# Mask sum and row maximum of one attention head in one VectorE pass, in place of one wide sum and two wide maxima

## The chip, the cores and the metric

The kernel runs on one core of a Trainium2 chip. The metric is the device time of one execution in microseconds (us). The kernel before took 636.31 us, the median of three runs (634.92 to 637.1).

## The reference

64 graphs of 128 nodes with 384 features go through one layer of masked attention with 12 heads of 32 features, a residual and a normalization. Cut to what matters:

```
q = split_heads(x @ Wq + bq)            # 64 graphs, 12 heads, 128 x 32
k = split_heads(x @ Wk + bk)
v = split_heads(x @ Wv + bv)
scores = einsum('bhqd,bhkd->bhqk', q, k) / sqrt(32)
scores = scores + beta * adj            # adj: 128 x 128 of a graph, the same for its 12 heads
scores = where(adj > 0, scores, -9e15)
probs = softmax(scores, axis=-1)
out = einsum('bhqk,bhkd->bhqd', probs, v)
result = layernorm(x + out)             # over the 384 features, eps 1e-5
```

## The kernel before

The work is a pipeline over 32 pairs of graphs. `p` is the pair and `s` (0 or 1) the graph in it. One call of `slot(p, par, s)` on each engine is a stage; `s == 0` is called the even slot here and `s == 1` the odd slot. The order of the work is written out by hand, per engine, in `slot`, and semaphores hold the engines together; pairs 2 to 29 run in a hardware loop of two pairs per turn. `graph_exists(p, s, back)` says whether the graph `back` stages earlier exists.

TensorE projects q, k and v of a pair (`project`, units 0 to 7, each nine matmuls of split-precision passes into one of two banks of `ps_proj`), makes the 12 score tiles of 128 x 128 of a graph (`scores`, L229, into the four banks of `ps_score`, three heads to a bank), transposes the 12 tiles of probabilities of the graph before it back into the same banks (`turn_probs`, L251), multiplies them with v (`attend`, L269, into `ps_attT`) and turns the result back (`turn_back`, L240). In a slot its order is: scores of one chunk, a projection unit, the other scores, `turn_back`, two units, `turn_probs`, a unit, `attend`.

`ps_score` is used twice in a slot. `scores` fills it, VectorE has to read it out, then `turn_probs` overwrites it with transposed probabilities, which ScalarE (first two banks, L370) and VectorE (last two banks, `copy_probsT`, L485) copy to SBUF, and only then the next `scores` may write. The semaphore `logits_ready` guards the second of these steps; `turned_a` and `turned_b` report the two halves of `turn_probs`.

VectorE adds the mask of the graph to all 12 heads in one instruction of 1536 columns (`make_logits`, L469) and takes the negated row maxima in two reductions of 768 columns, six heads each (`make_max`, L476). In the even slot its order is: scale the attention of an earlier graph (L498, L503), normalize another (L518), copy v of the pair's first graph (L492), `make_logits`, `statistics` (L510), copy v of the second graph (L492), `make_max` of half 0, `copy_probsT`, `bn_aggr` (L544), `make_max` of half 1, `make_mask` for the next pair (L454 to L458). In the odd slot it is: scale, normalize, `split_x` of a later pair (L446, L448), `make_logits`, `statistics`, `make_max` of half 0, `copy_probsT`, `bn_aggr`, `make_max` of half 1. TensorE's projection unit 1, which stands behind `turn_probs` in the even slot, waits for the second copy of v (`v_copied`).

ScalarE takes the exponential of each head with the negated maximum as bias and the sum of the row as a second output (`exps`, L350), and waits for `max_ready` at head 0 and at head 6. Five heads of a graph are done in its own slot and seven in the next. ScalarE also copies q and k out of `ps_proj`. GpSimd adds the residual and makes the reciprocal standard deviation (L577 to L599).

Of the kernel before, what the change touches and what calls it, by code (L numbers as in the profile page):

```python
# [31 lines left out]
ACT = mybir.ActivationFunctionType  # L32
ALU = mybir.AluOpType
AX_X = mybir.AxisListType.X

MASKED = -9000000000000000.0
EPS = 1e-5


def graph_attention(nc, xT, x, adj, wq, wk, wv, bq, bk, bv, beta, identity, out):  # L40
    B, N, D = x.shape
    P = 128
    H = 12
    HD = D // H
    C = D // P
    J = H // C
# [5 lines left out]
    with ExitStack() as ctx:  # L52
        def sb(name, shape, dt=F32):
            return ctx.enter_context(nc.sbuf_tensor(name, shape, dt))

        def sem(name):
            return ctx.enter_context(nc.semaphore(name))
# [22 lines left out]
        mask_neg = sb("mask_neg", [P, 2, N])  # L80
        mask_pos = sb("mask_pos", [P, 2, N])
        mask = [sb(f"mask{i}", [P, 2, N]) for i in range(2)]
        logits = [sb(f"logits{i}", [P, J, C, N]) for i in range(2)]
        neg_max = [sb(f"neg_max{i}", [P, H]) for i in range(2)]
        probs = [sb(f"probs{i}", [P, J, C, N]) for i in range(2)]
        row_sum = [sb(f"row_sum{i}", [P, J, C]) for i in range(4)]
# [14 lines left out]
        ps_score = ctx.enter_context(nc.psum_tensor("ps_score", [P, J, 512], F32))  # L101
# [26 lines left out]
        qk_copied = sem("qk_copied")  # L128
        v_copied = sem("v_copied")

        max_ready = sem("max_ready")
        probs_ready = sem("probs_ready")

        scores_done = sem("scores_done")
        logits_ready = sem("logits_ready")
        turned_a = sem("turned_a")
        turned_b = sem("turned_b")
        probsT_a = sem("probsT_a")
# [13 lines left out]
        def graph_exists(p, s, back):  # L152

            return not isinstance(p, int) or 0 <= 2 * p + s - back < B

        def pair_exists(p):
            return not isinstance(p, int) or p < PAIRS
# [57 lines left out]
        def _(pe):  # L215
            def scores(p, par, s, chunks):

                if chunks[0] == 0:
                    if graph_exists(p, s, 2):
                        pe.wait_ge(probsT_a, 2 * p + s - 1)  # L220
                        pe.wait_ge(probsT_b, 2 * p + s - 1)
                    elif graph_exists(p, s, 1):
                        pe.wait_ge(logits_ready, 2 * p + s)
                for c in chunks:
                    if s == 0:
                        pe.wait_ge(qk_copied, 6 * p + 4 + c)
                    for j in range(J):
                        rows = slice(HD * j, HD * j + HD)
                        mm = pe.matmul(ps_score[:, j, c * N:(c + 1) * N], qT[par][rows, c, s * N:(s + 1) * N],  # L229
                                       kT[par][rows, c, s * N:(s + 1) * N], start=True, stop=True)  # L230
                if chunks[-1] == C - 1:
                    mm.then_inc(scores_done, 1)
# [9 lines left out]

            def turn_probs(p, s):

                if graph_exists(p, s, 0):
                    pe.wait_ge(logits_ready, 2 * p + s + 1)
                for j in range(J):
                    if j % (J // 2) == 0:
                        pe.wait_ge(probs_ready, 4 * p + 2 * s - 1 + j // (J // 2))
                    for c in range(C):  # L250
                        mm = pe.transpose(ps_score[:, j, c * N:(c + 1) * N], probs[1 - s][:, j, c, :], ident[:])  # L251
                    if j == J // 2 - 1:
                        mm.then_inc(turned_a, 1)
                mm.then_inc(turned_b, 1)
# [83 lines left out]
        def _(act):  # L338
            def exps(p, par, s, back, first, last):

                t = (s + back) % 2
                if first == 0:
                    act.wait_ge(max_ready, 4 * p + 2 * (s - back) + 1)
                    if graph_exists(p, s, back + 2):
                        act.wait_ge(turned_b, 2 * p + s - back - 1)
                for i in range(first, last):
                    if i == H // 2:
                        act.wait_ge(max_ready, 4 * p + 2 * (s - back) + 2)
                    j, c = i // C, i % C
                    e = act.activation(probs[t][:, j, c, :], logits[t][:, j, c, :], ACT.Exp,  # L350
                                       bias=neg_max[t][:, i:i + 1],
                                       accum_out=row_sum[(2 * par + s - back) % 4][:, j, c:c + 1])
                    if i in (H // 2 - 1, H - 1):
                        e.then_inc(probs_ready, 1)
# [78 lines left out]
        def _(dve):  # L433
# [17 lines left out]
            def make_mask(p, par, n):  # L451

                dve.wait_ge(adj_loaded[par], 16 * n)
                dve.tensor_scalar(mask_neg[:], adj_raw[par][:], 0.0, MASKED, ALU.is_le, ALU.mult)  # L454
                dve.tensor_scalar(mask_pos[:], adj_raw[par][:], 0.0, beta_col[:], ALU.max, ALU.mult)\  # L455
# [4 lines left out]
            def make_logits(p, par, s):  # L460

                b = 2 * p + s
                dve.wait_ge(scores_done, b + 1)
                if s == 0:
                    dve.wait_ge(mask_ready, p + 1)
                if graph_exists(p, s, 2):
                    dve.wait_ge(probs_ready, 4 * p + 2 * s - 2)
                of_graph = mask[par][:, s, :].unsqueeze(1).unsqueeze(1).broadcast_to([P, J, C, N])
                dve.tensor_tensor(logits[s][:], ps_score[:, :, 0:D].rearrange("p j (c n) -> p j c n", c=C),  # L469
                                  of_graph, ALU.add).then_inc(logits_ready, 1)  # L470

            def make_max(p, s, half):

                dve.wait_ge(logits_ready, 2 * p + s + 1)
                rows = slice(half * J // 2, (half + 1) * J // 2)
                dve.tensor_reduce(neg_max[s][:, half * H // 2:(half + 1) * H // 2],  # L476
                                  logits[s][:, rows].rearrange("p j c n -> p (j c) n"), AX_X, ALU.max,
                                  negate=True).then_inc(max_ready, 1)

            def copy_probsT(p, s):  # L480

# [26 lines left out]
            def statistics(p, s):  # L508
                dve.wait_ge(y_ready, 2 * p + s - 2)
                dve.bn_stats(stats[:], y[1 - s][:]).then_inc(stats_ready, 1)  # L510

            def normalize(p, par, s, stored):

                n = 2 * p + s - 3
                dve.wait_ge(rstd_ready, n)
                if s == 0 and stored is not None:
                    dve.wait_ge(out_stored[par], 16 * stored)
                dve.tensor_scalar(normed[par][:, s, :], y[s][:], mean_var[s][:, 0:1], rstd[s][:, 0:1],  # L518
                                  ALU.subtract, ALU.mult).then_inc(normed_ready, 1)

            def slot(p, par, s, quad):
                if graph_exists(p, s, 3):
                    scale_attended(p, par, s)
                if graph_exists(p, s, 4):
                    stored = quad - 1 if not isinstance(p, int) or p >= 4 else None
                    normalize(p, par, s, stored)
                if s == 0 and pair_exists(p):
                    copy_v(p, par, 0)
                if s == 1 and pair_exists(p + 2):
                    split_x(p + 2, par, quad + 2)  # L530
                if graph_exists(p, s, 0):
                    make_logits(p, par, s)
                if graph_exists(p, s, 3):
                    statistics(p, s)
                if s == 0 and pair_exists(p):
                    copy_v(p, par, 1)
                if graph_exists(p, s, 0):
                    make_max(p, s, 0)
                if graph_exists(p, s, 3):
                    dve.wait_ge(stats_ready, 2 * p + s - 2)  # L540
                if graph_exists(p, s, 0) and graph_exists(p, s, 1):
                    copy_probsT(p, s)
                if graph_exists(p, s, 3):
                    dve.bn_aggr(mean_var[1 - s][:], stats[:]).then_inc(meanvar_ready, 1)  # L544
                if not graph_exists(p, s, 0) and graph_exists(p, s, 1):
                    copy_probsT(p, s)
                if graph_exists(p, s, 0):
                    make_max(p, s, 1)
                if s == 0 and pair_exists(p + 1):
                    make_mask(p + 1, 1 - par, quad + 1 + par)  # L550

# [19 lines left out]
        def _(pool):  # L571
# [38 lines left out]
            pool.dma_start(beta_col[:], beta.to_broadcast([P, 1])).then_inc(const_loaded, 16)  # L610
            pool.memset(eps[:], EPS)
            pool.memset(power[:], -0.5).then_inc(power_ready, 1)
# [44 lines left out]
```

## Time and profile before

| | value |
|---|---|
| median of three runs | 636.31 us (634.92 to 637.1) |
| span of the profiled execution | 634.2 us |
| TensorE matmul busy | 583.5 us, 92% |
| VectorE busy | 549.5 us, 87% |
| ScalarE busy | 467.8 us, 74% |
| GpSimd busy | 176.7 us, 28% |
| TensorE clock granted over the span | 0.987 of full speed |

The span goes from the first to the last instruction of one profiled execution. That execution's own time is not listed apart from its span; the span lies 2.1 us under the median of the runs and 0.7 us under the fastest of them. Busy shares count an instruction from its reported start to its reported end; on VectorE and ScalarE the next instruction starts some 0.09 us before the end of the one ahead of it, so what an instruction takes from its engine is read from start to start.

### The profile page before, as it was taken

The page shows a single profiled execution, that of the slowest core. Times are in us where ns is not written, and L with a number is a line of the kernel's source. Part 1 is how long each engine was busy: PE and PEld are TensorE (multiplying, and loading weights), DVE is VectorE, ACT ScalarE, POOL GpSimd, SP SyncE. Part 2 cuts the span into 40 slices and gives each one's busy share as a digit, 9 for nine tenths or more (in the row PEclk, how much of TensorE's full clock was granted, in tenths as well). Part 3 has the DMA queues.
Part 4 walks back from the last instruction along what each step waited for, and adds up shares of the span by engine and source line. Part 5 has one row for each costly group of instructions (what it writes and reads, how often), then busy time and mean ns, then how long its engine had stood idle before and what let it go on. Part 6 is the DMA issues. An engine that isn't in the chain of part 4 may idle for free.

```text
span 634.2 us, 18239 instructions
## 1 busy us (share of the span) xinstructions
PE 583.5 (92%) x6336; PEld 525.1 (83%) x6336; DVE 549.5 (87%) x809; ACT 467.8 (74%) x1868; POOL 176.7 (28%) x233
## 2 busy tenths in 40 slices
PE   5899999999999999999999999999999999999983
PEld 5788888889888889888889888889888889888962
DVE  4878898998898998898998898998898998898884
ACT  4587778777778777778777778777778777778772
POOL 1103233133233133233133233133233133233233
PEclk9999999999999999999999999999999999999985
DMA  7300222210222210222210222210222220211101
GB/s 245 117 18 18 84 84 83 83 62 21 83 83 83 83 58 24 83 83 83 83 59 23 83 83 83 83 59 24 83 83 83 83 63 20 83 58 51 52 26 50
DMA packets 32415, 44.18 MB, mean 70 GB/s; under 512 B 2320, under 2 KB 28304, under 8 KB 32400
## 3 DMA queue, kind: packets, MB, share of 16 engines
q1 hardware_dynamic: 32304, 43.98, 21.7%
q8 instruction: 9, 0.15, 0.1%
q14 instruction: 6, 0.05, 0.0%
q0 software_dynamic: 96, 0.00, 0.0%
HBM read 31.40 MB, written 12.58 MB: 69 GB/s over the span
## 4 chain that ended last, share of the span: by engine, by line
PE 51%; DVE 31%; issue 13%; ACT 2%; DMA 1%; DVEq 1%; SPq 0%; POOL 0%; POOLq 0%
PE ps_proj L293 17%; PE ps_proj L290 11%; PE ps_score L251 8%; DVE logits L469 8%; DVE neg_max L476 8%; PE ps_attT L269 6%; PE ps_score L229 6%; DVE xT_hi L446 6%; DVE probsT L485 3%; PE ps_att L240 3%; DVE normed L518 2%; DVE mask_pos L455 1%; DVE inv_sum L498 1%; ACT probs L350 1%; DMA w_raw<-in_wk 1%
## 5 line engine op out<-in xcount | busy, mean ns | idle before, releaser
L350 ACT ACTIVATE probs<-logits,neg_max 128x128 f32<-128x128 f32 x768 | 298.9, 393 | 0.1
L290 PE MATMUL ps_proj<-xT_hi,w_hi 128*128 128x256 f32 x576 | 173.6, 301 | 6.5 <-DVE w_lo L438 5.8
L290 PE MATMUL ps_proj<-xT_hi,w_lo 128*128 128x256 f32 x576 | 162.6, 282 | 0.0
L290 PE MATMUL ps_proj<-xT_lo,w_hi 128*128 128x256 f32 x576 | 162.5, 282 | 0.0
L350 ACT ACTIVATION_READ_ACCUMULATOR probs<-logits,neg_max 128x1 f32 x768 | 146.7, 191 | 0.0
L251 PE MATMUL ps_score<-ident,probs 128*128 128x128 f32 x768 | 97.4, 277 | 33.0 <-DVE logits L469 30.6
L469 DVE TENSOR_TENSOR logits<-ps_score,mask 128x1536 f32<-128x1536 f32 x64 | 112.3, 1754 | 8.3 <-PE ps_score L229 7.8
L476 DVE TENSOR_REDUCE neg_max<-logits 128x6 f32<-128x768 f32 x128 | 119.0, 931 | 0.0
L290 PEld LDWEIGHTS ps_proj<-xT_hi,w_hi 128*128 128x128 f32 x576 | 109.2, 190 | 10.8 <-DVE xT_lo L448 5.7
L251 PEld LDWEIGHTS ps_score<-ident,probs 128*128 128x128 f32 x768 | 84.7, 141 | 39.7 <-issue 34.2
L595 POOL TENSOR_TENSOR var_eps<-mean_var,eps 128x1 f32<-128x1 f32 x64 | 12.1, 190 | 354.0 <-DVE mean_var L544 354.0
L290 PEld LDWEIGHTS ps_proj<-xT_hi,w_lo 128*128 128x128 f32 x576 | 109.5, 190 | 0.0
L290 PEld LDWEIGHTS ps_proj<-xT_lo,w_hi 128*128 128x128 f32 x576 | 109.4, 190 | 0.0
L362 ACT ACTIVATE qT<-ps_proj,bqs_col 128x256 f32<-128x256 f32 x96 | 45.0, 470 | 74.2 <-PE ps_proj L290 71.0
L485 DVE COPY probsT<-ps_score 128x768 f32<-128x768 f32 x64 | 61.3, 958 | 41.7 <-issue 37.4
L588 POOL TENSOR_TENSOR y<-attended,x_bv 128x384 f32<-128x384 f32 x64 | 70.9, 1109 | 80.9 <-DVE attended L503 80.9
L370 ACT COPY probsT<-ps_score 128x768 f32<-128x768 f32 x64 | 51.2, 800 | 46.6 <-PE ps_score L251 45.3
L229 PE MATMUL ps_score<-kT,qT 32*128 32x128 f32 x1536 | 78.4, 304 | 0.0
L229 PEld LDWEIGHTS ps_score<-kT,qT 32*128 32x128 f32 x1536 | 54.2, 184 | 24.7 <-issue 20.3
L269 PE MATMUL ps_attT<-probsT,v 128*32 128x128 f32 x1536 | 74.4, 281 | 0.3 <-ACT probsT L370 0.2
L293 PE MATMUL ps_proj<-w_hi,xT_hi 128*128 128x384 f32 x192 | 71.0, 370 | 2.7 <-DVE w_lo L438 2.7
L293 PE MATMUL ps_proj<-w_lo,xT_hi 128*128 128x384 f32 x192 | 64.9, 338 | 0.0
(36 smaller groups left out, 763.6 us busy)
## 6 DMA issues: line engine op xcount, KB each, us to landing
xT_raw<-in_xT SPq DMA_DIRECT2D x32, 384.0 KB, 3.7
x_nat<-in_x SPq DMA_DIRECT2D x32, 384.0 KB, 3.4
out<-normed SPq DMA_DIRECT2D x32, 384.0 KB, 2.7
adj_raw<-in_adj SPq DMA_DIRECT2D x32, 128.0 KB, 3.2
w_raw<-in_wq SPq DMA_DIRECT2D x3, 192.0 KB, 3.7
w_raw<-in_wk SPq DMA_DIRECT2D x3, 192.0 KB, 6.3
w_raw<-in_wv SPq DMA_DIRECT2D x3, 192.0 KB, 6.4
bv_row<-in_bv SPq DMA_DIRECT2D x1, 192.0 KB, 5.6
```

What stands on the lines that cost most here:

```text
L229: mm = pe.matmul(ps_score[:, j, c * N:(c + 1) * N], qT[par][rows, c, s * N:(s + 1) * N], kT[par][rows, c, s * N:(s + 1) * N], start=True, ...
L251: mm = pe.transpose(ps_score[:, j, c * N:(c + 1) * N], probs[1 - s][:, j, c, :], ident[:])
L269: mm = pe.matmul(ps_attT[HD * j:HD * j + HD, c * N:(c + 1) * N], v_of[:, 1 - s, h * HD:(h + 1) * HD], probsT[1 - s][:, j, c, :], start=Tru ...
L290: mm = pe.matmul(ps_proj[:, u % 2, 0:W2], w_half[:, u // C, c, m * P:(m + 1) * P], x_half[par][:, c, :], start=(n == 0), stop=(n == 3 * C ...
L293: mm = pe.matmul(ps_proj[:, u % 2, 0:D], x_half[par][:, c, (u - 6) * N:(u - 5) * N], w_half[:, 2, c, :], start=(n == 0), stop=(n == 3 * C ...
L350: e = act.activation(probs[t][:, j, c, :], logits[t][:, j, c, :], ACT.Exp, bias=neg_max[t][:, i:i + 1], accum_out=row_sum[(2 * par + s - b ...
L362: act.activation(dst[par][:, u % C, :], ps_proj[:, u % 2, 0:W2], ACT.Identity, bias=bias[:, u % C:u % C + 1], scale=scale).then_inc(qk_cop ...
L370: act.copy(probsT[1 - s][:, 0:J // 2].rearrange("p j c n -> p j (c n)"), ps_score[:, 0:J // 2, 0:D]).then_inc(probsT_a, 1)
L469: dve.tensor_tensor(logits[s][:], ps_score[:, :, 0:D].rearrange("p j (c n) -> p j c n", c=C), of_graph, ALU.add).then_inc(logits_ready, 1)
L476: dve.tensor_reduce(neg_max[s][:, half * H // 2:(half + 1) * H // 2], logits[s][:, rows].rearrange("p j c n -> p (j c) n"), AX_X, ALU.max, ...
L485: dve.tensor_copy(probsT[1 - s][:, J // 2:J].rearrange("p j c n -> p j (c n)"), ps_score[:, J // 2:J, 0:D]).then_inc(probsT_b, 1)
L588: pool.tensor_tensor(y[1 - s][:], attended[:], x_of[:, 1 - s, :], ALU.add).then_inc(y_ready, 1)
```

## The change

For each graph the one wide sum (`make_logits`) and the two reductions (`make_max`) go. In their place stand twelve calls of `tensor_tensor_reduce` on 128 columns, one per head: each reads the score tile from PSUM and the mask, writes -(score + mask) to `neg_logits` and the minimum of that row, which is the negated maximum, to a column of `neg_max`. ScalarE takes the exponential with scale -1. `max_ready` is raised after head 6 and after head 12. `logits_ready` goes; TensorE's `turn_probs` waits for `max_ready` of the first half ahead of its first six transposes and of the second half ahead of the last six.

```diff
-                of_graph = mask[par][:, s, :].unsqueeze(1).unsqueeze(1).broadcast_to([P, J, C, N])
-                dve.tensor_tensor(logits[s][:], ps_score[:, :, 0:D].rearrange("p j (c n) -> p j c n", c=C),
-                                  of_graph, ALU.add).then_inc(logits_ready, 1)
-
-            def make_max(p, s, half):
-
-                dve.wait_ge(logits_ready, 2 * p + s + 1)
-                rows = slice(half * J // 2, (half + 1) * J // 2)
-                dve.tensor_reduce(neg_max[s][:, half * H // 2:(half + 1) * H // 2],
-                                  logits[s][:, rows].rearrange("p j c n -> p (j c) n"), AX_X, ALU.max,
-                                  negate=True).then_inc(max_ready, 1)
+                dve.sem_inc(logits_begun, 1)
+                for i in range(H):
+                    j, c = i // C, i % C
+                    m = dve.tensor_tensor_reduce(neg_logits[s][:, j, c, :], ps_score[:, j, c * N:(c + 1) * N],
+                                                 mask[par][:, s, :], -1.0, F32_MAX, ALU.add, ALU.min,
+                                                 neg_max[s][:, i:i + 1])
+                    if i in (H // 2 - 1, H - 1):
+                        m.then_inc(max_ready, 1)
...
                     elif graph_exists(p, s, 1):
-                        pe.wait_ge(logits_ready, 2 * p + s)
+                        pe.wait_ge(max_ready, 4 * p + 2 * s)
...
-                if graph_exists(p, s, 0):
-                    pe.wait_ge(logits_ready, 2 * p + s + 1)
                 for j in range(J):
                     if j % (J // 2) == 0:
+                        if graph_exists(p, s, 0):
+                            pe.wait_ge(max_ready, 4 * p + 2 * s + 1 + j // (J // 2))
                         pe.wait_ge(probs_ready, 4 * p + 2 * s - 1 + j // (J // 2))
...
-                    e = act.activation(probs[t][:, j, c, :], logits[t][:, j, c, :], ACT.Exp,
-                                       bias=neg_max[t][:, i:i + 1],
+                    e = act.activation(probs[t][:, j, c, :], neg_logits[t][:, j, c, :], ACT.Exp,
+                                       bias=neg_max[t][:, i:i + 1], scale=-1.0,
...
-                if graph_exists(p, s, 0):
-                    make_max(p, s, 0)
                 if graph_exists(p, s, 3):
                     dve.wait_ge(stats_ready, 2 * p + s - 2)
...
-                if graph_exists(p, s, 0):
-                    make_max(p, s, 1)
                 if s == 0 and pair_exists(p + 1):
```

VectorE, the odd slot in the loop, from the second part of `split_x` to the start of the next slot, before:

```order
L448 TENSOR_TENSOR xT_lo<-xT_raw,xT_hi 128x768 [waits xhi_ready]
L463 REGISTER_ALU
L469 TENSOR_TENSOR logits<-ps_score,mask 128x1536 [waits probs_ready,scores_done]
L510 BN_STATS stats<-y 128x6 [waits y_ready]
L476 TENSOR_REDUCE neg_max<-logits 128x6 [waits logits_ready]
L485 COPY probsT<-ps_score 128x768 [waits attT_done,turned_b,stats_ready]
L544 BN_AGGR mean_var<-stats 128x2
L476 TENSOR_REDUCE neg_max<-logits 128x6 [waits logits_ready]
```

The same place in the changed kernel; of the twelve pairs of rows on L472 only the first stands here, since the other eleven repeat it without its wait:

```order
L449 TENSOR_TENSOR xT_lo<-xT_raw,xT_hi 128x768 [waits xhi_ready]
L464 REGISTER_ALU
L472 ISA neg_logits,neg_max<-ps_score,mask 128x128 [waits scores_done,probs_ready]
L472 ISA neg_max 128x1
...
L508 BN_STATS stats<-y 128x6 [waits y_ready]
L483 COPY probsT<-ps_score 128x768 [waits attT_done,turned_b,stats_ready]
L540 BN_AGGR mean_var<-stats 128x2
```

Each call of `tensor_tensor_reduce` is two instructions on VectorE: the pass over 128 columns and one that writes a single column of `neg_max`. Three instructions of a graph have become 24, and no maximum stands behind `bn_aggr` any more.

TensorE, `turn_probs` of the odd slot in the loop, before:

```order
L249 REGISTER_ALU [waits logits_ready]
L251 MATMUL ps_score<-ident,probs 128x128 [waits probs_ready]
L251 MATMUL ps_score<-ident,probs 128x128 x5
L249 REGISTER_ALU
L251 MATMUL ps_score<-ident,probs 128x128 [waits probs_ready]
L251 MATMUL ps_score<-ident,probs 128x128 x5
```

And in the changed kernel:

```order
L249 REGISTER_ALU
L252 MATMUL ps_score<-ident,probs 128x128 [waits probs_ready,max_ready]
L252 MATMUL ps_score<-ident,probs 128x128 x5
L249 REGISTER_ALU
L252 MATMUL ps_score<-ident,probs 128x128 [waits probs_ready,max_ready]
L252 MATMUL ps_score<-ident,probs 128x128 x5
```

The one wait ahead of all twelve transposes has become a wait ahead of each half.

## Rows read from the trace of the kernel before

**Rows 1.** The page: span, and the busy time of each engine.
```profile
span 634.2 us, 18239 instructions
PE 583.5 (92%) x6336; PEld 525.1 (83%) x6336; DVE 549.5 (87%) x809; ACT 467.8 (74%) x1868; POOL 176.7 (28%) x233
```

**Rows 2.** Busy time in two neighbouring stretches of one pair each, with granted clock.
```profile
299.00:318.02 19.02, 17.99 (x199) 16.27 (x199) 17.02 (x26) 14.44 (x59) 5.45 (x8) 1.00 0.22 69
318.02:337.04 19.02, 17.99 (x199) 16.27 (x200) 17.01 (x26) 14.43 (x59) 5.44 (x8) 1.00 0.22 69
```

**Rows 3.** Waits: engine, line, releaser; us in total, times, longest.
```profile
DVE probsT L485 <- issue: 37.4, 60, 1.2
PE ps_score L251 <- DVE logits L469: 30.6, 30, 1.4
```

**Rows 4.** Timeline of VectorE: start us, duration us, instruction, idle time before it.
```profile
301.48 1.76 DVE L469 TENSOR_TENSOR logits<-ps_score,mask 128x1536 f32<-128x1536 f32 x1 [0.22 <-PE ps_score L229]
303.15 0.55 DVE L510 BATCH_NORM_STATS2 stats<-y 128x6 f32<-128x384 f32 x1
303.62 0.54 DVE L492 COPY v<-ps_proj 128x384 f32<-128x384 f32 x1
304.08 0.94 DVE L476 TENSOR_REDUCE neg_max<-logits 128x6 f32<-128x768 f32 x1
305.86 0.96 DVE L485 COPY probsT<-ps_score 128x768 f32<-128x768 f32 x1 [0.83 <-issue]
306.73 0.17 DVE L544 BATCH_NORM_AGGREGATE mean_var<-stats 128x2 f32<-128x6 f32 x1
306.82 0.92 DVE L476 TENSOR_REDUCE neg_max<-logits 128x6 f32<-128x768 f32 x1
307.65 0.29 DVE L454 TENSOR_SCALAR mask_neg<-adj_raw 128x256 f32<-128x256 f32 x1
...
309.31 0.47 DVE L518 TENSOR_SCALAR normed<-y,mean_var,rstd 128x384 f32<-128x384 f32 x1
309.70 1.36 DVE L446 CAST xT_hi<-xT_raw 128x768 fp32r<-128x768 f32 x1
311.09 0.96 DVE L448 TENSOR_TENSOR xT_lo<-xT_raw,xT_hi 128x768 fp32r<-128x768 f32 x1
311.97 1.75 DVE L469 TENSOR_TENSOR logits<-ps_score,mask 128x1536 f32<-128x1536 f32 x1
```

**Rows 5.** Timeline of TensorE around the two turns of the pair.
```profile
304.29 1.48 PE L251 MATMUL ps_score<-ident,probs 128*128 128x128 f32 x12
305.52 0.37 PE L290 MATMUL ps_proj<-xT_hi,w_hi 128*128 128x256 f32 x1
...
312.55 0.27 PE L290 MATMUL ps_proj<-xT_lo,w_hi 128*128 128x256 f32 x1
313.85 1.53 PE L251 MATMUL ps_score<-ident,probs 128*128 128x128 f32 x12 [1.03 <-DVE logits L469]
315.13 0.36 PE L290 MATMUL ps_proj<-xT_hi,w_hi 128*128 128x256 f32 x1
```

**Rows 6.** Chain that ended last, in order of time, around the odd slot.
```profile
311.97 1.76 DVE logits L469
313.73 0.12 issue
313.85 1.53 PE ps_score L251 x12
```

**Rows 7.** Timeline of ScalarE: two heads of the exponential, each with its row sum.
```profile
299.66 0.39 ACT L350 ACTIVATE probs<-logits,neg_max 128x128 f32<-128x128 f32 x1
299.95 0.19 ACT L350 ACTIVATION_READ_ACCUMULATOR probs<-logits,neg_max 128x1 f32 x1
300.04 0.39 ACT L350 ACTIVATE probs<-logits,neg_max 128x128 f32<-128x128 f32 x1
```

**Rows 8.** Timeline of GpSimd: the end of the reciprocal standard deviation.
```profile
307.25 0.55 POOL L599 TENSOR_TENSOR rstd<-var_eps,power 128x1 f32<-128x1 f32 x1
```

More of the change, by code:

```diff
@@ L36 @@
 MASKED = -9000000000000000.0
+F32_MAX = 3.4028234663852886e38
 EPS = 1e-5
@@ L82, in graph_attention @@
         mask = [sb(f"mask{i}", [P, 2, N]) for i in range(2)]
-        logits = [sb(f"logits{i}", [P, J, C, N]) for i in range(2)]
+        neg_logits = [sb(f"neg_logits{i}", [P, J, C, N]) for i in range(2)]
         neg_max = [sb(f"neg_max{i}", [P, H]) for i in range(2)]
@@ L129, in graph_attention @@
         v_copied = sem("v_copied")
+        logits_begun = sem("logits_begun")
         max_ready = sem("max_ready")
@@ L134, in graph_attention @@
         scores_done = sem("scores_done")
-        logits_ready = sem("logits_ready")
         turned_a = sem("turned_a")
```

## Prediction

> **What bounds the kernel now.** I read the page first, then stretches of one pair, then the waits, then the timelines of VectorE and TensorE against each other. The page shows TensorE busy 92% of the span and VectorE 87%, neither full [rows 1]. A pair takes 19.02 us, and two neighbouring pairs agree to the hundredth, at full granted clock; VectorE is busy 17.0 us of it and ScalarE 14.4 [rows 2]. So no single engine sets the pace. The table of waits says what does: TensorE stands before `turn_probs` for the wide sum, 30 times, 30.6 us in all, and VectorE stands before `copy_probsT`, 60 times, 37.4 us in all, put down to nothing ("issue") but ending when the transposes are done [rows 3]. The two engines wait for each other, in turn, around `ps_score`.
>
> The reader is to see the ring in the two timelines. In the even slot the wide sum starts at 301.48, and its end, near 303.24, lies well ahead of TensorE, which comes to `turn_probs` at 304.29 straight from the projection: here TensorE leads, and VectorE waits 0.83 us for it, to 305.86 [rows 4, 5]. From there VectorE leads: copy, `bn_aggr`, the second maximum, the mask, scaling, normalizing, `split_x`, up to the wide sum of the odd slot at 311.97, for which TensorE has waited 1.03 us [rows 4, 5]. It turns at 313.85, 1.88 after that sum began, and is on its next unit at 315.13 [rows 5, 6]. From there on it works without a break to the next even turn. A pair is thus one VectorE stretch (305.86 to 313.72) and one TensorE stretch, and anything that moves 315.13 moves the whole period.
>
> **What the change removes.** In the VectorE stretch the second maximum of the even slot goes: from 306.82 to 307.65, 0.83 us [rows 4]. The first maximum of each slot, and the second of the odd slot, are not on the ring: the first stands in VectorE's wait for the transposes, and after the second of the odd slot TensorE leads.
>
> **What it adds.** The trace has no such pass, so its price is built from neighbours, start to start, since that is what an instruction takes from VectorE. The wide sum takes 1.67 us for 1536 columns and the copy of v, also out of PSUM, 0.46 us for 384 [rows 4]. The difference, 1.21 over 1152 columns, is 1.05 ns a column, and 0.46 less 384 of those leaves 0.06 us an instruction. A pass of 128 columns is then 0.134 + 0.06 = 0.195 us. For the second instruction, one column, the nearest row is `bn_aggr`, six elements in and two out: the next instruction starts 0.09 us after it [rows 4]. One head comes to a = 0.285 us, twelve to 3.42 us. Ends for a: 0.195 if the single column costs nothing beside the pass; 0.38 if it goes as ScalarE's exponential with its row sum does, which is the same form of pair on 128 columns, 0.29 to the second instruction and 0.09 from it [rows 7]. (Reported durations would give still more, but they overlap.) I take 0.285, because the rows it is built from are VectorE's own and one of them reads PSUM; the wide rows and a slot price fit VectorE better than another engine's latency.
>
> Against what it replaces this is nearly even work: 1.67 + 2 x 0.83 = 3.33 us before, 3.42 now. The work is not the point. The point is what has to be done before TensorE may go on. Before, `turn_probs` needed the sum alone, 1.67 of the 3.33. Now its second half needs all twelve passes, 3.42: the maxima, which lay beside the transposes, have moved ahead of half of them.
>
> **The even slot.** The passes start at 301.48 as the sum did, since `scores` is no later against TensorE. The last one is visible to TensorE at 301.48 + 3.42 + 0.21 = 305.11 (0.21 is the tail: 0.08 by which `bn_aggr`'s 0.17 outlasts its 0.09, and 0.13 from the sum's end, 313.72, to the turn [rows 4, 5]). Twelve transposes take 304.29 to 305.52, 1.23, a half 0.615 [rows 5], so the second half would start at 304.905 and now starts 0.21 late. `copy_probsT` starts 0.21 late too, and the rest of VectorE's stretch is 0.83 shorter: the odd slot's passes start 0.62 earlier, at 311.35. Two more things move here. The copy of v for which TensorE's next unit waits stood ahead of the first maximum; it now stands behind all twelve passes and `statistics` (0.47), and ends at 301.48 + 3.42 + 0.47 + 0.54 = 305.91, with some 0.1 to be seen at 306.01. TensorE would have wanted it at 305.52, so it is 0.49 late. That is covered by its wait before the odd turn: the last matmul ahead of it ends at 312.82 [rows 5], now 313.31, about when the first half of the odd passes is done (below), and what counts there is the second half. If that cover were gone, it would cost up to 0.49 a pair. And `normed` waits for the standard deviation, which `bn_aggr` starts: ready at 307.80 [rows 8], 0.21 later now, 308.0, while `normed` would start at 309.31 - 0.62 = 308.69; covered by 0.7.
>
> **The odd slot.** First half visible at 311.35 + 1.71 + 0.21 = 313.27; TensorE, there at 313.31, turns six tiles to 313.93 and stands for 1.05. Second half visible at 311.35 + 3.42 + 0.21 = 314.98, plus 0.615 is 315.60, against 315.13 before: 0.47 us later. That is the period's change. ScalarE is not drawn in: its maxima come earlier than before, and it has 4.6 us of a pair free [rows 2]. Reading two banks of `ps_score` while TensorE writes the other two is new on VectorE; I price it at nothing, since ScalarE's copy of one half already lies beside the other half's transposes.
>
> **Sum.** 30 pairs show the wait that makes the ring [rows 3]; 30 x 0.47 = 14.1 us on a span of 634.2. The median of the runs lies 2.1 above that span; I put the change on the median: 636.3 + 14.1 = 650.4 us, slower by 2.2%.
>
> The price a decides more than anything else. While the even half is late, a pair's change is 24 a - 6.37, for the twelve passes count twice, so 0.01 us in a is 7.2 us in the time. Below a = 0.2675 the even half is not late and it is 12 a - 3.16; it is zero at a = 0.263, only 0.022 under my value.
>
> **The rivals.** *Faster: the single column hides.* If it overlaps the tail of its pass, as the row maximum's few outputs seem to (768 columns in 0.83 leave 0.03 an instruction [rows 4]), a = 0.134 + 0.03 + 0.09 = 0.25 and the change is 12 x 0.25 - 3.16 = -0.16 a pair, 5 us: 631.5. At the floor, a = 0.195, it is -0.82 a pair, 611.7. For it: the missing second maximum is really on the ring. Against: nothing on VectorE or ScalarE starts sooner than 0.09 after a small instruction here. It decides from a = 0.263 down.
>
> *Much slower: each small instruction pays its whole latency.* At a = 0.38, ScalarE's form, the change is 24 x 0.38 - 6.37 = 2.75 a pair, 82 us: 719. For it: the forms are alike, and the pass is one that this trace has not seen. Against: VectorE's rows show starts 0.09 ahead of the end before. A milder form, a = 0.32, gives 1.31 a pair, 39 us: 675.6.
> The Trainium skill, "VectorE: DVE Perf Modes", section on the TRN2 errata, says that many small tiles each pay a latency that a large tile pays once, and asks for tiles of 512 elements or more; its table has 120 + columns cycles out of PSUM and 58 + columns out of SBUF. By that table a head would be about 0.26 + 0.06 = 0.32 us and the kernel about 675.6 us, an estimate from that page; the trace's 0.06 start to start after a PSUM read is half of what the page has.
>
> *No change: it doesn't reach the ring.* With a between 0.26 and 0.266 the lost overlap and the removed maximum cancel: 635 to 638. The same would come if the first half's earlier start let TensorE do something useful, but nothing else stands between its halves.
>
> **How the numbers follow.** Chances: a from 0.267 to 0.30, the forecast, 50% (638 to 661; its own range 640 to 662); above 0.30, 23%; from 0.258 to 0.267 about even, 10%; below, 17%. The range reaches to 632 below and 680 above, which leaves out the floor case and the ScalarE price, some 10% on each side. A difference of 0.3%, 1.9 us, is about what a measurement of this kernel can tell from no change. Faster 17%, same 10%, slower 73%.
>
> **What would show it.** Right: on VectorE twelve pairs of rows per graph, some 0.285 us a head from start to start; in the odd slot TensorE's turn broken in two, six transposes, a stand of about 1 us, six more; the idle time before `copy_probsT` in the even slot nearly gone; a pair of 19.5 us. If the odd turn isn't broken, or a is under 0.26, the sum is wrong, and if the pair grows by more than 1 us, the price of the single column is. What would also make it wrong: a stall of VectorE's instruction stream with 24 instructions in the place of three, or a TensorE that arrives at the odd turn later than the second half of the passes.

## The result, and the profile after

The changed kernel takes 617.24 us (median of four runs, 615.58 to 617.77) against 636.19 before (four runs here): a ratio of 0.970, 95% interval 0.968 to 0.972. It is 3% faster where 2.2% slower was forecast, and below the stated range of 632 to 680.

The page of the changed kernel:

```profile
span 615.8 us, 19762 instructions
PE 583.2 (95%) x6336; PEld 524.0 (85%) x6336; DVE 515.2 (84%) x2153; ACT 467.5 (76%) x1868; POOL 177.1 (29%) x233
```

TensorE and ScalarE are busy for the same time as in [rows 1]; VectorE is busy 34 us less, with 1344 instructions more. One pair, as in [rows 2] (the stretch and its length; the busy time of TensorE, of its weight loads, of VectorE, ScalarE and GpSimd, each with its number of instructions; the granted clock, the share of the DMA engines and GB/s):

```profile
313.30:331.60 18.30, 17.99 (x199) 16.23 (x199) 16.13 (x70) 14.44 (x59) 5.46 (x7) 1.00 0.24 72
```

A pair takes 18.30 us in place of 19.02, at the same full clock. Thirty of them are 21.6 us; the span is only 18.4 shorter. Of the 3.2 us between, 2.7 lie at the start: the first `attend` stands at 34.63 us here and at 31.91 before. Over the ten kernels traced for this document it stands between 31.91 and 35.96, though none of them touches the loads with which the program starts, and it does not follow the time in which the loads of the first weight land (6.0 us beside a first `attend` at 32.06 in one kernel, 3.5 beside 33.85 in another). Why the start moves is open.

The groups of instructions of VectorE (busy us, mean ns):

```profile
L472 DVE CUSTOM_DVE_ANT_0 neg_logits<-ps_score,mask 128x128 f32<-128x128 f32 x768 | 167.2, 286 | 16.3 <-PE ps_score L230 16.3
L516 DVE TENSOR_SCALAR normed<-y,mean_var,rstd 128x384 f32<-128x384 f32 x64 | 76.9, 1201 | 7.5 <-POOL rstd L593 5.5
L472 DVE DVE_READ_ACCUMULATOR2_ANT neg_max<- 128x1 f32 x768 | 63.9, 83 | 0.1
```

By busy time a head would be 0.286 + 0.083 = 0.37 us. The timeline of VectorE, the odd slot and parts of the even slot behind it (start us, duration us, as in [rows 4]), says otherwise:

```profile
303.96 0.28 DVE L472 CUSTOM_DVE_ANT_0 neg_logits<-ps_score,mask 128x128 f32<-128x128 f32 x1
304.17 0.08 DVE L472 DVE_READ_ACCUMULATOR2_ANT neg_max<- 128x1 f32 x1
304.17 0.28 DVE L472 CUSTOM_DVE_ANT_0 neg_logits<-ps_score,mask 128x128 f32<-128x128 f32 x1
...
306.28 0.28 DVE L472 CUSTOM_DVE_ANT_0 neg_logits<-ps_score,mask 128x128 f32<-128x128 f32 x1
306.49 0.08 DVE L472 DVE_READ_ACCUMULATOR2_ANT neg_max<- 128x1 f32 x1
306.49 0.55 DVE L508 BATCH_NORM_STATS2 stats<-y 128x6 f32<-128x384 f32 x1
...
309.67 1.88 DVE L516 TENSOR_SCALAR normed<-y,mean_var,rstd 128x384 f32<-128x384 f32 x1 [0.24 <-POOL rstd L593]
311.85 0.56 DVE L490 COPY v<-ps_proj 128x384 f32<-128x384 f32 x1 [0.30 <-PE ps_proj L294]
312.87 0.29 DVE L472 CUSTOM_DVE_ANT_0 neg_logits<-ps_score,mask 128x128 f32<-128x128 f32 x1 [0.47 <-PE ps_score L230]
...
317.00 0.96 DVE L483 COPY probsT<-ps_score 128x768 f32<-128x768 f32 x1 [0.57 <-issue]
317.87 0.17 DVE L540 BATCH_NORM_AGGREGATE mean_var<-stats 128x2 f32<-128x6 f32 x1
317.96 0.27 DVE L455 TENSOR_SCALAR mask_neg<-adj_raw 128x256 f32<-128x256 f32 x1
```

The instruction that writes the single column starts at 304.17, and the next pass starts at 304.17 too. Twelve heads go from 303.96 to 306.49: 2.53 us, 0.211 a head. (In the trace's own nanoseconds the two starts are the same at 764 of the 768 reads, so what a read takes cannot be told apart from its pass; 0.211 is the price of both.) TensorE around the same turns, as in [rows 5]:

```profile
305.50 0.82 PE L252 MATMUL ps_score<-ident,probs 128*128 128x128 f32 x6
306.63 0.88 PE L252 MATMUL ps_score<-ident,probs 128*128 128x128 f32 x6 [0.31 <-DVE neg_max L472]
307.26 0.36 PE L291 MATMUL ps_proj<-xT_hi,w_hi 128*128 128x256 f32 x1
...
315.43 1.47 PE L252 MATMUL ps_score<-ident,probs 128*128 128x128 f32 x12
```

The odd turn is broken in two, as forecast. Its first six transposes start without a wait, the second six 0.14 after the last pass has gone by; with half a turn of 0.615 TensorE stands for 306.63 - 305.50 - 0.615 = 0.51 us. The even turn is whole.

### The profile page after: what moved, and what is told of

Same layout as the page of the kernel before. It is cut to its first block and busy times, and to the rows that moved or that the text cites. A ratio compares the mean times of both kernels' runs of the same rounds, so it can differ in the third digit from the quotient of the medians.

```text
span 615.8 us, 19762 instructions
## 1 busy us (share of the span) xinstructions
PE 583.2 (95%) x6336; PEld 524.0 (85%) x6336; DVE 515.2 (84%) x2153; ACT 467.5 (76%) x1868; POOL 177.1 (29%) x233
## 5 line engine op out<-in xcount | busy, mean ns | idle before, releaser
L351 ACT ACTIVATE probs<-neg_logits,neg_max 128x128 f32<-128x128 f32 x768 | 298.7, 393 | 0.0
L472 DVE CUSTOM_DVE_ANT_0 neg_logits<-ps_score,mask 128x128 f32<-128x128 f32 x768 | 167.2, 286 | 16.3 <-PE ps_score L230 16.3
L351 ACT ACTIVATION_READ_ACCUMULATOR probs<-neg_logits,neg_max 128x1 f32 x768 | 146.1, 190 | 0.0
L252 PE MATMUL ps_score<-ident,probs 128*128 128x128 f32 x768 | 102.0, 276 | 13.0 <-DVE neg_max L472 10.9
L252 PEld LDWEIGHTS ps_score<-ident,probs 128*128 128x128 f32 x768 | 85.1, 141 | 21.0 <-DVE neg_max L472 18.4
L516 DVE TENSOR_SCALAR normed<-y,mean_var,rstd 128x384 f32<-128x384 f32 x64 | 76.9, 1201 | 7.5 <-POOL rstd L593 5.5
L270 PE MATMUL ps_attT<-probsT,v 128*32 128x128 f32 x1536 | 73.0, 278 | 0.6 <-DVE probsT L483 0.6
L363 ACT ACTIVATE kT<-ps_proj,bk_col 128x256 f32<-128x256 f32 x96 | 45.0, 470 | 29.7 <-PE ps_proj L291 29.4
```

The lines of the kernel that those rows point to most:

```text
L270: mm = pe.matmul(ps_attT[HD * j:HD * j + HD, c * N:(c + 1) * N], v_of[:, 1 - s, h * HD:(h + 1) * HD], probsT[1 - s][:, j, c, :], start=Tru ...
L351: e = act.activation(probs[t][:, j, c, :], neg_logits[t][:, j, c, :], ACT.Exp, bias=neg_max[t][:, i:i + 1], scale=-1.0, accum_out=row_sum[ ...
L363: act.activation(dst[par][:, u % C, :], ps_proj[:, u % 2, 0:W2], ACT.Identity, bias=bias[:, u % C:u % C + 1], scale=scale).then_inc(qk_cop ...
L472: m = dve.tensor_tensor_reduce(neg_logits[s][:, j, c, :], ps_score[:, j, c * N:(c + 1) * N], mask[par][:, s, :], -1.0, F32_MAX, ALU.add, A ...
```

## The experiments

A turn is one `turn_probs`, an odd turn that of the odd slot; the ring is the prediction's loop of waits, in which TensorE leads into the even turn and VectorE into the odd one. Theory 1 is this ring with one number changed: what ends the odd turn is the last pass plus the transposes still behind it, and the single column takes no time of its own. Theory 2, the rival, is that VectorE simply has less to do (3.33 us a graph before, 2.53 now) and that where the work stands is of no matter. Where no interval is given, the time is that of one run, and the reading rests on the length of its pairs.

**One wait for all twelve passes.**

```diff
+                if graph_exists(p, s, 0):
+                    pe.wait_ge(max_ready, 4 * p + 2 * s + 2)
                 for j in range(J):
                     if j % (J // 2) == 0:
-                        if graph_exists(p, s, 0):
-                            pe.wait_ge(max_ready, 4 * p + 2 * s + 1 + j // (J // 2))
```

> The changed kernel, but TensorE waits for all twelve passes before the first of its twelve transposes, as before it waited for the whole sum. Theory 1 (the ring: the odd turn ends when the passes are done plus the transposes still to come, and the single-column instruction takes no VectorE time): the odd turn now has 12 transposes behind the last pass in place of 6, 0.615 us a pair, 30 pairs, 18 us on 617: about 635 us, pair 18.9 us. Theory 2 (the gain is VectorE work saved, 3.33 us to 2.53 us a graph, wherever it lies): the work is unchanged, about 617 us.

Measured: 648.4 us. The direction is theory 1's and the size is above it. The timeline of TensorE:

```profile
301.87 1.53 PE L252 MATMUL ps_score<-ident,probs 128*128 128x128 f32 x12 [1.03 <-DVE neg_max L472]
311.43 1.52 PE L252 MATMUL ps_score<-ident,probs 128*128 128x128 f32 x12
321.05 1.53 PE L252 MATMUL ps_score<-ident,probs 128*128 128x128 f32 x12 [1.04 <-DVE neg_max L472]
...
340.33 1.52 PE L252 MATMUL ps_score<-ident,probs 128*128 128x128 f32 x12 [1.06 <-DVE neg_max L472]
```

One pair is 19.18 us (321.05 - 301.87) and the next 19.28; the two lengths take turns over the whole run, 19.23 in the mean, 0.93 above the changed kernel. In the first of them, 0.88 above it, 0.615 are the six transposes; the rest lies at the two turns. From the moment at which the second half of the odd turn would start to the even turn it is 8.80 us in the changed kernel (306.63 to 315.43) and 8.95 here (301.87 + 0.615 to 311.43): the even passes, too, now hold TensorE up, by 0.15, which the half-wise wait had hidden. The remaining 0.12 lies between the even turn and the odd one: the odd turn, which now begins with its wait, starts 0.21 after the last pass has gone by (301.66 to 301.87), as in the kernel before, where the second half of the broken turn starts 0.14 after it; and the even turn, now behind a wait, takes 1.28 in place of 1.23. 30 x 0.93 is 28 of the 31 us; 1.3 more is a later first `attend`. So the wait by halves is worth more than the expectation said, and with one wait the fused pass alone makes the pair longer than before, 19.23 against 19.02. Theory 2 falls here: the same work, 31 us more.

**An ordinary small instruction behind each pass.** A copy of one column, whose result nothing uses.

```diff
+        extra = sb("extra", [P, H])
...
+                    dve.tensor_copy(extra[:, i:i + 1], beta_col[:])
```

> The changed kernel with a one-column copy (128x1, SBUF to SBUF) behind each of the twelve passes; its result is used by nothing. Theory 1: an ordinary small instruction has the price that the prediction gave the second instruction, 0.06 to 0.09 us, a head takes 0.27 to 0.30 us, and by the ring (24 a - 6.5 a pair) the time is 635 to 657 us; that would show the ring right and the price of the second instruction wrong. Rival (any one-column instruction hides in the tail of a pass): a stays 0.211 and the time about 617 us.

Measured: 644.4 us. The timeline of VectorE:

```profile
309.24 0.28 DVE L473 CUSTOM_DVE_ANT_0 neg_logits<-ps_score,mask 128x128 f32<-128x128 f32 x1
309.45 0.08 DVE L473 DVE_READ_ACCUMULATOR2_ANT neg_max<- 128x1 f32 x1
309.45 0.15 DVE L478 COPY extra<-beta_col 128x1 f32<-128x1 f32 x1
309.51 0.28 DVE L473 CUSTOM_DVE_ANT_0 neg_logits<-ps_score,mask 128x128 f32<-128x128 f32 x1
```

In one run the two kinds of single column stand side by side: the copy starts with the accumulator's read, and the next pass 0.065 us after the copy. So not every small instruction hides; the accumulator's read does. Twelve heads take 3.26 us, 0.272 each, close to the price that the prediction had taken. The odd turns, one pair apart:

```profile
318.27 0.82 PE L253 MATMUL ps_score<-ident,probs 128*128 128x128 f32 x6
...
337.43 0.82 PE L253 MATMUL ps_score<-ident,probs 128*128 128x128 f32 x6
...
566.82 0.82 PE L253 MATMUL ps_score<-ident,probs 128*128 128x128 f32 x6
...
585.90 0.82 PE L253 MATMUL ps_score<-ident,probs 128*128 128x128 f32 x6
```

A pair is 19.16 or 19.08 us, in turn, 19.11 in the mean, against the 19.02 of the kernel before and the 18.30 of the changed one: at this price the gain becomes a loss, as the ring says. The size is met within 0.1: the prediction's formula, 24 a - 6.37, less 0.07 for each of its two tails, has +0.02 a pair, the trace +0.1. The whole time says less than the pairs. Of the 8.0 us above the kernel before only some 3 lie in thirty pairs; 3.6 are a later first `attend` (35.49), which the ring does not explain, and the rest lies in the first and the last pairs.

**Twelve plain sums.** The kernel before, its sum cut into 128 columns, the wide maxima kept.

```diff
-                of_graph = mask[par][:, s, :].unsqueeze(1).unsqueeze(1).broadcast_to([P, J, C, N])
-                dve.tensor_tensor(logits[s][:], ps_score[:, :, 0:D].rearrange("p j (c n) -> p j c n", c=C),
-                                  of_graph, ALU.add).then_inc(logits_ready, 1)
+                for i in range(H):
+                    j, c = i // C, i % C
+                    m = dve.tensor_tensor(logits[s][:, j, c, :], ps_score[:, j, c * N:(c + 1) * N],
+                                          mask[par][:, s, :], ALU.add)
+                m.then_inc(logits_ready, 1)
```

> The kernel before, with its wide sum cut into twelve sums of 128 columns and the two wide maxima left where they were. Theory 1 (in the pass all of the 0.211 us is the pass itself and the second instruction is free): a plain sum of 128 columns takes 0.20 to 0.21 us too, the twelve 2.5 us in place of 1.67, all of it on the ring in the odd slot, +0.86 us a pair: 662 us. Rival (the pass is dearer in price than a plain sum because the column is paid in it): a plain sum takes 0.12 to 0.15 us, 1.5 to 1.8 us for twelve, 634 to 640 us.

Measured: 657.6 us. The timeline of VectorE:

```profile
303.80 2.46 DVE L470 TENSOR_TENSOR logits<-ps_score,mask 128x128 f32<-128x128 f32 x12
306.17 0.56 DVE L512 BATCH_NORM_STATS2 stats<-y 128x6 f32<-128x384 f32 x1
```

And that of TensorE, two odd turns:

```profile
306.39 1.53 PE L251 MATMUL ps_score<-ident,probs 128*128 128x128 f32 x12 [1.74 <-DVE logits L470]
...
326.08 1.53 PE L251 MATMUL ps_score<-ident,probs 128*128 128x128 f32 x12 [1.75 <-DVE logits L470]
```

Twelve plain sums take 2.37 us, 0.1975 each (the prediction's price, 0.195, was right for this half). The fused pass with its minimum and its read takes 0.211: the maximum of a head costs 0.014 us, 0.16 us a graph, where the two reductions cost 1.66. The 0.70 by which the sums are longer than 1.67 lies on the ring: the pair is 19.69 (306.39 to 326.08), 0.67 above the kernel before, and 0.70 in the mean of the run. 30 x 0.70 is 21 us.

**The maximum moved, nothing fused.** The kernel before with the second maximum of the even slot ahead of the copy.

```diff
                 if graph_exists(p, s, 0):
                     make_max(p, s, 0)
+                    if s == 0:
+                        make_max(p, s, 1)
...
-                if graph_exists(p, s, 0):
+                if graph_exists(p, s, 0) and s == 1:
                     make_max(p, s, 1)
```

> The kernel before with one line moved: in the even slot the second wide maximum stands right behind the first, ahead of the copy of the transposed probabilities, in the time in which VectorE waits for TensorE. Theory 1 (the ring): 0.83 us leave VectorE's stretch of the ring, nothing takes their place, 30 x 0.83 = 25 us: about 611 us, although no work is saved. Theory 2 (work saved): no work is saved, about 636 us.

Measured: 612.37 us (611.44 to 614.36), a ratio of 0.963 (0.962 to 0.965) to the kernel before. Not an instruction is saved, and the gain is larger than that of the change; the pair is 18.18. The timeline of VectorE in the even slot:

```profile
311.25 1.80 DVE L476 TENSOR_REDUCE neg_max<-logits 128x6 f32<-128x768 f32 x2
312.96 0.95 DVE L485 COPY probsT<-ps_score 128x768 f32<-128x768 f32 x1
313.83 0.17 DVE L546 BATCH_NORM_AGGREGATE mean_var<-stats 128x2 f32<-128x6 f32 x1
313.92 0.27 DVE L454 TENSOR_SCALAR mask_neg<-adj_raw 128x256 f32<-128x256 f32 x1
```

The 0.83 us that stood idle before the copy in [rows 4] are filled by the second maximum, and the mask follows `bn_aggr` at once. This settles theory 2.

**Finer waits, and the input's splitting out of the way.** Four kernels; the kernel before took 635.65 us beside them. The first raises `max_ready` after each bank of three heads, and TensorE waits bank by bank (the counts in the other waits for `max_ready` change with it):

```diff
-                    if i in (H // 2 - 1, H - 1):
+                    if c == C - 1:
                         m.then_inc(max_ready, 1)
...
                 for j in range(J):
                     if j % (J // 2) == 0:
-                        if graph_exists(p, s, 0):
-                            pe.wait_ge(max_ready, 4 * p + 2 * s + 1 + j // (J // 2))
                         pe.wait_ge(probs_ready, 4 * p + 2 * s - 1 + j // (J // 2))
+                    if graph_exists(p, s, 0):
+                        pe.wait_ge(max_ready, 8 * p + 4 * s + 1 + j)
```

> The changed kernel with the wait of the turn cut finer: max_ready is raised after every three heads (one bank of the score tiles), and TensorE waits for one bank ahead of the three transposes that overwrite it. Theory 1 (the ring: odd turn ends with the last pass plus the transposes still to come): three transposes come behind the last pass in place of six, 0.31 us a pair less, 18.29 to 17.98 us, 30 pairs, 9 us: about 608 us. Theory 2 (work saved): the passes are the same, about 617 us.

The second also moves the splitting behind `bn_aggr`; the third moves it in the changed kernel without the finer waits:

```diff
-                if s == 1 and pair_exists(p + 2):
-                    split_x(p + 2, par, quad + 2)
                 if graph_exists(p, s, 0):
                     make_logits(p, par, s)
...
                 if s == 0 and pair_exists(p + 1):
                     make_mask(p + 1, 1 - par, quad + 1 + par)
+                if s == 1 and pair_exists(p + 2):
+                    split_x(p + 2, par, quad + 2)
```

> As the kernel by bank, and the splitting of a later pair's input (split_x, 2.3 us of VectorE) moved in the odd slot from ahead of the passes to behind bn_aggr, out of VectorE's stretch of the ring. Theory 1: TensorE no longer waits before either turn; its own work sets the pair, 19.02 less the 1.18 us that it waited before the odd turn in the kernel before, 17.85 us: about 604 us. If the passes of the even slot come late for it (normalizing held up as before), up to 0.9 us a pair are lost again, 604 to 630. Theory 2: work unchanged, about 617 us.

> The changed kernel with split_x moved behind bn_aggr of the odd slot and nothing else. Theory 1: with the passes starting as soon as the odd scores are there, the half-wise wait is no longer binding, and the time is that of the kernel that also waits by bank, about 604 us.

The fourth has no fused pass: the kernel with the maximum moved, its wide sum in two halves, each of which releases its half of the turn (TensorE's wait for `logits_ready` is put ahead of each half, as for `max_ready` in the change, and each maximum waits for its half).

```diff
-                of_graph = mask[par][:, s, :].unsqueeze(1).unsqueeze(1).broadcast_to([P, J, C, N])
+                of_graph = mask[par][:, s, :].unsqueeze(1).unsqueeze(1).broadcast_to([P, J // 2, C, N])
-                dve.tensor_tensor(logits[s][:], ps_score[:, :, 0:D].rearrange("p j (c n) -> p j c n", c=C),
-                                  of_graph, ALU.add).then_inc(logits_ready, 1)
+                for rows in (slice(0, J // 2), slice(J // 2, J)):
+                    dve.tensor_tensor(logits[s][:, rows],
+                                      ps_score[:, rows, 0:D].rearrange("p j (c n) -> p j c n", c=C),
+                                      of_graph, ALU.add).then_inc(logits_ready, 1)
```

> The kernel before with the second maximum of the even slot moved ahead of the copy (as in the run with the early maximum), and the wide sum in two halves of 768 columns, each releasing its half of the turn. No fused pass. Theory 1: the 0.18 us that TensorE still waits before the odd turn goes, 18.18 to 17.99 us a pair, 30 pairs, 5.5 us under the run with the early maximum: about 607 us, with VectorE's own work 0.07 us a graph above that of the kernel before. Theory 2 (work saved): 636 to 640 us.

| kernel | us, median of four | ratio to before, 95% interval |
|---|---|---|
| by bank | 607.15 | 0.954 (0.953 to 0.956) |
| by bank, splitting late | 602.38 | 0.947 (0.945 to 0.948) |
| changed kernel, splitting late | 603.42 | 0.949 (0.947 to 0.951) |
| no fused pass, maximum early, sum in halves | 601.89 | 0.947 (0.944 to 0.949) |

The first three are within 2 us of what theory 1 expected, the fourth 5 below it: it had gone by the 0.18 us that the trace of the kernel with the maximum moved records as idle before the odd turn, but from start to start that turn is 0.34 late (301.45 to 301.91, where the step without a wait is 0.12). By bank the pair is 17.97 in the mean, where 17.98 was expected. The last three are alike within their intervals, though one does its masks and maxima in fused passes and another in the old wide instructions: the first four score tiles of the even slot, one pair apart on TensorE, in the kernel by bank with the splitting late,

```profile
301.81 0.50 PE L230 MATMUL ps_score<-kT,qT 32*128 32x128 f32 x8
...
319.59 0.50 PE L230 MATMUL ps_score<-kT,qT 32*128 32x128 f32 x8
```

and in the kernel without a fused pass,

```profile
300.18 0.50 PE L229 MATMUL ps_score<-kT,qT 32*128 32x128 f32 x8
...
317.96 0.50 PE L229 MATMUL ps_score<-kT,qT 32*128 32x128 f32 x8
```

Both are 17.78 us apart. One stretch of each, the kernel by bank with the splitting late first:

```profile
300.00:318.00 18.00, 18.00 (x203) 16.48 (x201) 15.10 (x68) 14.66 (x60) 6.42 (x7) 1.00 0.24 73
300.00:317.78 17.78, 17.78 (x204) 16.25 (x198) 16.95 (x28) 14.54 (x60) 5.45 (x8) 1.00 0.26 74
```

VectorE is busy 84% of the time in the one and 95% in the other, and the pair is the same. TensorE is reported busy throughout, and in the tables of waits it stands before a turn for VectorE twice in the one run (1.6 us) and once in the other (0.8 us), where it did so 30 times in the kernel before [rows 3]. (Busy throughout is not enough by itself: the kernel by bank is reported so too, and its odd turn takes 1.69 us in place of 1.47, with its waits inside.) There is no ring any more; the kernel is bound by TensorE, and what the fused pass saves on VectorE is worth nothing there.

## Why the prediction was wrong

The step that failed is one term, "for the second instruction, one column, the nearest row is `bn_aggr`": 0.09 us were taken, and it costs nothing that can be read (the next pass starts with it). The pass itself was put at 0.195; pass and read together measure 0.211, and a plain sum 0.1975. So a is 0.211, not 0.285, which is below the point of no change that the prediction had put at 0.263. Its own formula for that side, 12 a - 3.16, gives -0.63 us a pair and, over 30 pairs, 617.4 us on the median of 636.3. That this meets the measured 617.24 is luck. The pair in fact lost 0.72: the last pass is seen by TensorE 0.14 after it has gone by, not 0.21, which is worth 0.07 (the 0.21 does hold where a turn begins with its wait, as with the one wait above). That is some 2.7 us more gain, and the later start of the profiled execution is 2.7 us of loss.

- *The ring* (TensorE leads into the even turn, VectorE into the odd one) was right: all eight kernels moved the pair the way it says. The one with a single wait moved it further, by 0.93 in place of 0.615, and the last three stop at TensorE's own work, which is 17.78 us a pair, not the 17.85 to 17.99 that the expectations had.
- *The removed maximum, 0.83 us on the ring* was right, as the run that only moves it shows: 24 us of the 25 expected.
- *Maxima ahead of half of the transposes*, the reason for the forecast's sign, exists: TensorE stands 0.51 us in the broken turn where 1.05 was forecast, and the kernel by bank gains 10 us by shortening it. At the true price it is smaller than what the removed maximum gives.
- *The even slot* is not late at 0.211, as the formula says for a under 0.2675; VectorE still waits 0.57 us for its copy, where the forecast had that wait nearly gone. That the passes start as early as the sum did was not right: they start 2.56 to 2.65 us ahead of the even turn (312.87 to 315.43), the sum 2.72 to 2.81 (301.48 to 304.29). At 0.211 there is room for that; at 0.272, with the copies, it is on the ring.
- *The rival "the single column hides"*, at 17%, was the case. It had been marked down because "nothing on VectorE or ScalarE starts sooner than 0.09 after a small instruction here". That was true of the rows and did not bear on this instruction. (Its terms, 0.134 + 0.03 + 0.09, add up to 0.254 and 633 us, not 0.25 and 631.5.) The ends of the price reached to it: the floor of a, 0.195, was written down and gave 611.7, but the range was cut at 632.
- *The rival of whole latencies*, and with it the table of the Trainium skill ("VectorE: DVE Perf Modes", the section on the TRN2 errata), would have had 0.32 us or more for a head. The runs do not bear it out: 0.211 for 128 columns out of PSUM, with the read. That many small tiles cost more than a large one does show, at a lower price: twelve plain sums take 2.37 us, one wide sum 1.67.
- *`normed` covered by 0.7* holds in the odd half of the ring; in the other slot it now waits 0.24 for the standard deviation and takes 1.88 us (309.67), and VectorE then waits 0.30 for TensorE all the same, as it did before, so it costs nothing.
- *Passes beside transposes*, priced at nothing, do cost nothing that shows: those of the odd slot go on starting 0.21 apart while TensorE turns its first six tiles.

## What to carry to other kernels

Where two engines hand a buffer back and forth, price a change by what it puts between the one's last wait and the other's next start, not by the work it saves: moving one reduction into a wait gave more than fusing it away. When the sign of a forecast hangs on the price of an instruction that the trace has never seen, and the break-even lies between its bounds, the range has to hold both signs up to those bounds. A consumer that waits by halves or by banks starts on what is done while the producer goes on: here the halves were worth 28 us and the banks another 10, until TensorE's own work set the time.

## What was not expected of the hardware

The read of VectorE's accumulator has a reported duration of 83 ns and takes hardly any time from the engine: the pass behind it starts with it, and pass, minimum and read together take 0.014 us more than a plain sum of the same size. ScalarE's read in the same form takes 0.09 us from start to start [rows 7], and an ordinary copy of one column on VectorE 0.065.
